# Self-attention heads begin after six projected pieces instead of seven, six query pieces beside the steps, one more output projection behind them

### What is the reference?

```python
# x: (512, 1024); H=16 heads of 64, HKV=4 key heads; causal over 512 tokens
x = x + xattn(layernorm(x), ctx)          # 8192 cached keys, before the change's stage
h = layernorm(x)                          # input of the self-attention
q = h @ Wq + h @ q_A @ q_B
k = h @ Wk + h @ k_A @ k_B
v = h @ Wv + h @ v_A @ v_B
q, k = rms_norm(q), rms_norm(k)           # per head
q, k = rope(q, cos, sin), rope(k, cos, sin)
q = q * q_gain
attn = softmax(causal(q @ k.T * HD ** -0.5))
y = attn @ v
vn = v / max(norm(v), 1e-12)
y_out = y - sum(y * vn) * vn
x = x + y_out @ Wproj + y_out @ p_A @ p_B
x = x + moe_ffn(layernorm(x))             # after the change's stage
```

### What was edited?

The constant `AHEAD` goes from 7 to 6, so piece 6, which is (1, 1), is projected beside the first steps. Everything that is counted from it moves by three steps, and of the outputs only 0 to 4 lie beside steps; output 5 is projected behind them, and `third_norm(1)` with half of the statistics goes behind them too. Before the heads, weight piece 3 is split ahead of the low-rank product's copy, and pieces 4 and 5 are split before all but the first of the pieces are copied, squared and rotated.

```diff
--- before.py
+++ after.py
@@ -408,10 +408,10 @@
 MAXC = (2 * T - 16) // P + 16
 
 ORDER = ((0, 0), (0, 1), (0, 2), (0, 3), (1, 0), (2, 0), (1, 1), (2, 1), (1, 2), (1, 3), (2, 2), (2, 3))
-AHEAD = 7
+AHEAD = 6
 FILLED = PIECES - AHEAD
 TAKEN = [3 * i + 3 for i in range(FILLED)]
-PIECE_SLOTS = {5: 5, 6: 9, 7: 13, 8: 19, 9: 25, 10: 31, 11: 37}
+PIECE_SLOTS = {5: 5, 6: 13, 7: 19, 8: 25, 9: 31, 10: 37, 11: 43}
 ROWS_SLOTS = {8: 28, 9: 30, 10: 40, 11: 42, 12: 55, 13: 57}
 FILL_PARTS = (((0, 1), (2,)), ((3, 4), (5,)), ((6,), (7,)))
 
@@ -548,7 +548,7 @@
             return by_heads(row, i)[:, :, k * 32:(k + 1) * 32]
 
         def piece_bank(i):
-            return bank[:, (2, 3, 4, 5, 7, 6, 4)[i] if i < AHEAD else FILL_BANK, :]
+            return bank[:, (2, 3, 4, 5, 7, 6)[i] if i < AHEAD else FILL_BANK, :]
 
         def turn_bank(i):
             return bank[:, i % 2 if i < 5 else Y_BANK, :]
@@ -712,8 +712,6 @@
                                    ALU.pow).then_inc(s["vnorm"], 1)
                 root(5)
                 turn_by_sin(5)
-                root(6)
-                turn_by_sin(6)
                 for st in range(3, UNITS + 4):
                     if st % 2 == 0 and st >= 4:
                         part_along((st - 4) // 2)
@@ -723,11 +721,11 @@
                         root(AHEAD + TAKEN.index(st))
                     if st - 1 in TAKEN:
                         turn_by_sin(AHEAD + TAKEN.index(st - 1))
-                    if st == 20:
+                    if st == 23:
                         tables()
-                    if st == 24:
+                    if st == 27:
                         ln.rstd(pool, 2, mean_var, rstd, consts, 0)
-                    if st == 30:
+                    if st == 33:
                         ln.rstd(pool, 2, mean_var, rstd, consts, 1)
                         pool.wait_ge(s["xt_ready"], 4 * TB - 2)
                         pool.memset(f32(F["rw_pair"]), 0.0).then_inc(d["consts_done"], 1)
@@ -841,7 +839,7 @@
                     if 2 <= i < 5:
                         pe.wait_ge(s["qk_read"], i - 1)
                     if i == 5:
-                        pe.wait_ge(s["piece_copied"], AHEAD)
+                        pe.wait_ge(s["piece_copied"], TB)
                     for k in range(4):
                         mm = pe.transpose(turn_bank(i)[:, k * P:(k + 1) * P],
                                           piece_row(i)[:, k * P:(k + 1) * P], ident[:, :])
@@ -867,9 +865,6 @@
                 project_low(5)
                 turn_piece(0)
                 turn_piece(1)
-                pe.wait_ge(s["piece_copied"], 3)
-                project(1, 1, 0, DB, piece_bank(6))
-                project_low(6)
                 turn_piece(2)
                 turn_piece(3)
                 turn_piece(4)
@@ -1000,6 +995,7 @@
                 pe.wait_ge(s["y_done"], UNITS)
                 turn_y(4 * TB - 2)
                 turn_y(4 * TB - 1)
+                output(5, 0, DB)
                 turn_xn(0)
                 turn_xn(1)
                 output(6, 0, DB)
@@ -1124,21 +1120,18 @@
                 for n in range(4, 8):
                     xt_hi(n)
                 weights_hi(2)
+                weights_hi(3)
                 act.wait_ge(s["lr_ready"], 1)
                 act.wait_ge(b["pv_ready"], STEPS)
                 act.activation(lr_hi[:, :], bank[:, 6, :], ACT.Copy).then_inc(s["lr_hi"], 1)
-                weights_hi(3)
+                weights_hi(4)
                 take_piece(0)
-                take_piece(1)
-                weights_hi(4)
-                take_piece(2)
-                take_piece(3)
                 weights_hi(5)
-                take_piece(4)
+                for i in range(1, 5):
+                    take_piece(i)
                 take_piece(5)
                 for i in range(4):
                     turned_piece(i)
-                copy_piece(6)
                 turned_piece(4)
 
                 def slot(k):
@@ -1157,12 +1150,10 @@
                         pt_act(st - 1)
                     if st < UNITS:
                         exps(st)
-                    if st == 0:
-                        square_piece(6)
                     if st in TAKEN:
                         square_piece(AHEAD + TAKEN.index(st))
                     slot(2 * st + 1)
-                    for w, turn in ((6, 10), (7, 11), (8, 16), (9, 17)):
+                    for w, turn in ((6, 13), (7, 14), (8, 19), (9, 20)):
                         if st == turn:
                             weights_hi(w)
 
@@ -1435,25 +1426,20 @@
                 dve.tensor_scalar(B_m[:, :, :], f32(B_m[:, :, :]), stack_mask[:, 4:5], None,
                                   ALU.mult).then_inc(s["table_split"], 1)
                 dve.tensor_scalar(gain[:, :], gain[:, :], float(HD) ** -0.5, None, ALU.mult).then_inc(s["gained"], 1)
+                weights_lo(3)
                 dve.wait_ge(s["lr_hi"], 1)
                 dve.wait_ge(b["y_cleared"], 16)
                 dve.scalar_tensor_tensor(lr_s[:, :], f32(lr_hi[:, :]), stack_mask[:, 0:1], bank[:, 6, :],
                                          ALU.mult, ALU.add).then_inc(s["lr_lo"], 1)
                 dve.tensor_tensor(lr_lo[:, :], bank[:, 6, :], f32(lr_hi[:, :]), ALU.subtract).then_inc(s["lr_lo"], 1)
-                weights_lo(3)
                 dve.wait_ge(s["gained"], 1)
+                weights_lo(4)
+                weights_lo(5)
                 turn_by_cos(0)
-                turn_by_cos(1)
-                rotate(0)
-                weights_lo(4)
-                turn_by_cos(2)
-                rotate(1)
-                turn_by_cos(3)
-                rotate(2)
-                weights_lo(5)
-                rotate(3)
+                for i in range(1, 5):
+                    turn_by_cos(i)
+                    rotate(i - 1)
                 unit_values()
-                turn_by_cos(4)
                 rotate(4)
 
                 def slot(k):
@@ -1462,8 +1448,8 @@
                             xt_lo(n)
 
                 for st in range(UNITS + 2):
-                    if st >= 19 and st % 3 == 1:
-                        add_out((st - 19) // 3)
+                    if st >= 22 and st % 3 == 1:
+                        add_out((st - 22) // 3)
                     slot(2 * st)
                     if st < UNITS:
                         maxima(st)
@@ -1482,26 +1468,25 @@
                     if st == 1:
                         rotate(5)
                         unit_values_2()
-                    if st == 2:
-                        turn_by_cos(6)
-                    if st == 3:
-                        rotate(6)
                     if st - 1 in TAKEN:
                         turn_by_cos(AHEAD + TAKEN.index(st - 1))
                     if st - 2 in TAKEN:
                         rotate(AHEAD + TAKEN.index(st - 2))
-                    for w, turn in ((6, 10), (7, 12), (8, 16), (9, 18)):
+                    for w, turn in ((6, 13), (7, 14), (8, 19), (9, 21)):
                         if st == turn:
                             weights_lo(w)
-                    if st >= 20 and st % 3 == 2:
-                        half_stats((st - 20) // 6, (st - 20) // 3 % 2)
-                    if st in (27, 33):
-                        third_norm((st - 27) // 6)
+                    if st >= 23 and st % 3 == 2:
+                        half_stats((st - 23) // 6, (st - 23) // 3 % 2)
+                    if st == 29:
+                        third_norm(0)
                 dot(15)
                 take_along(15)
-                add_out(5)
+                add_out(4)
                 xt_lo(4 * TB - 2)
                 xt_lo(4 * TB - 1)
+                half_stats(2, 0)
+                third_norm(1)
+                add_out(5)
                 half_stats(2, 1)
                 for n in range(4):
                     xn_lo(n)
```

### Where does the old version spend its time?

One profiled execution on the slowest core, in us unless ns is written; L12 is line 12 of the kernel. 1 busy time (PEld: TensorE's weight loads), 2 busy tenths in 40 slices (PEclk: granted clock), 3 DMA queues, 4 the chain that ended last, 5 costly groups with the idle time before them and its releaser, 6 DMA issues. The chain is left out here.

```text
span 1461.8 us, 18196 instructions
## 1 busy us (share of the span) xinstructions
PE 1416.0 (97%) x6676; PEld 1156.6 (79%) x6676; DVE 844.9 (58%) x1232; ACT 529.3 (36%) x947; POOL 203.7 (14%) x264
## 2 busy tenths in 40 slices
PE   7999999999999999999999999799998999998998
PEld 6888788888888888888888888676777888877786
DVE  5564455555454545555454556578765576765655
ACT  3222322322233222322223212565432436665561
POOL 3000100000000000000000000555211022122132
PEclk9999999999999999999999999999999899999999
DMA  7353643333333333333333322201100566876766
GB/s 255 144 201 116 264 161 112 116 108 114 130 109 114 108 123 121 115 108 109 134 108 114 110 94 87 87 1 59 34 1 1 179 224 234 287 270 213 269 224 216
DMA packets 43486, 203.64 MB, mean 139 GB/s; under 512 B 5232, under 2 KB 5296, under 8 KB 31984
## 3 DMA queue, kind: packets, MB, share of 16 engines
q1 hardware_dynamic: 30016, 152.32, 29.8%
q0 software_dynamic: 9568, 36.35, 7.8%
q10 hardware_dynamic: 3840, 14.16, 2.4%
HBM read 182.36 MB, written 20.45 MB: 139 GB/s over the span
## 5 line engine op out<-in xcount | busy, mean ns | idle before, releaser
L32 PE MATMUL banks<-V_hi,b_PT_hi 128*128 128x512 f32 x512 | 205.6, 401 | 0.0
L32 PE MATMUL banks<-K_hi,QT_hi 128*128 128x512 f32 x512 | 199.9, 390 | 2.5 <-PEq L157 2.5
L34 PE MATMUL banks<-V_hi,b_PT_lo 128*128 128x512 f32 x512 | 200.2, 391 | 0.0
L1024 ACT ACTIVATE b_PT_hi<-banks 128x512 fp32r<-128x512 f32 x64 | 38.4, 599 | 446.5 <-PE banks L757 446.5
L34 PE MATMUL banks<-K_hi,QT_lo 128*128 128x512 f32 x512 | 200.0, 391 | 0.0
L33 PE MATMUL banks<-K_lo,QT_hi 128*128 128x512 f32 x512 | 199.9, 390 | 0.0
L33 PE MATMUL banks<-V_lo,b_PT_hi 128*128 128x512 f32 x512 | 199.6, 390 | 0.0
L1249 DVE TENSOR_TENSOR b_scores<-banks,b_scores 128x512 f32<-128x512 f32 x64 | 44.2, 691 | 203.4 <-PE banks L34 203.4
L642 POOL DMA_DIRECT2D b_scores<-mask x60 | 32.3, 539 | 640.8 <-PE banks L757 622.9
L2183 DVE TENSOR_TENSOR e_lo<-e_raw,e_hi 128x1024 fp32r<-128x1024 f32 x80 | 94.8, 1230 | 42.0 <-ACT e_hi L2019 40.9
L32 PEld LDWEIGHTS banks<-K_hi,QT_hi 128*128 128x128 f32 x512 | 96.5, 189 | 22.9 <-issue 2.9
(11 more groups left out here) (327 smaller groups left out, 2764.9 us busy)
## 6 DMA issues: line engine op xcount, KB each, us to landing
raw<-kv SPq DMA_DIRECT2D x60, 1024.0 KB, 4.7
e_raw<-w_up SPq DMA_DIRECT2D x40, 512.0 KB, 5.3
e_raw<-w_down SPq DMA_DIRECT2D x40, 512.0 KB, 6.1
b_scores<-mask POOLq DMA_DIRECT2D x64, 256.0 KB, 2.9
d_s_raw<-shared_w SPq DMA_DIRECT2D x32, 512.0 KB, 5.0
raw<-xattn_w SPq DMA_DIRECT2D x11, 1024.0 KB, 4.8
y_dram<-c_zeros ACTq DMA_DIRECT2D x1, 6656.0 KB, 28.1
raw<-attn_w SPq DMA_DIRECT2D x6, 1024.0 KB, 4.7
```

The source lines that it names most:

```text
L32: pe.matmul(out, lhs_hi, rhs_hi, start=first, stop=False)
L34: return pe.matmul(out, lhs_lo, rhs_hi, start=False, stop=last)
L1024: act.activation(PT_hi[:, u % 2, :], T_ps[:, u % 2, :], ACT.Copy).then_inc(b["pt_hi"], 1)
```

### How fast was the old version?

| | before |
|---|---|
| time, median of 3 runs | 1456.71 us |
| lowest and highest | 1453.94 and 1459.86 us |
| profiled execution, its own time | 1463.41 us |
| its span in the profile | 1461.8 us |
| mean granted TensorE clock | 0.988 |
| TensorE busy | 1416.0 us, 97% |
| VectorE busy | 844.9 us, 58% |
| ScalarE busy | 529.3 us, 36% |
| GpSimd busy | 203.7 us, 14% |

### Faster or slower?

| | before | after |
|---|---|---|
| time, median of 6 runs | 1456.28 us | 1465.59 us |
| lowest and highest | 1453.94 and 1460.78 us | 1463.74 and 1467.43 us |
| profiled execution, its own time | 1463.41 us | 1465.50 us |
| its span in the profile | 1461.8 us | 1463.9 us |

The account below looks back on a forecast made before the run. TensorE, busy for 97% of the span, was taken as the bound, so only its gaps and slow matmuls could pay. The terms -8.7 + 5.6 + 2 + 1 came to nearly 0, giving 1456.5 us, range 1452 to 1461 us.

Parts of the forecast that it names:

- The end of the last projection that the heads need: Ahead of the heads: splitting weights first takes some 9 to 10 us off query piece (2, 0), ending near 929.5 us.
- The start of the heads: Heads still wait for piece 4's rotation, its GpSimd chain starting later; they begin at about 940.3 us, 8.7 us sooner.
- The low clock at the first steps: First matmuls of the heads: TensorE has stood nearly idle for 10 us, so they run at the low clock, +2 us.
- The output behind the steps: Piece (1, 1) moves beside the steps and pushes one output of the same size behind them, fully exposed: +5.6 us.
- The meeting of weight splits, pieces and output rows on VectorE: Value norms' power and piece 5's root hold VectorE in step 0; splits and a piece meet in 13, 14: about +1 us.
- The sum: All terms together, -8.7 + 5.6 + 2 + 1, said to be nearly 0, so 1456.5 us.
- The strongest way to end slower: VectorE's splits and rotations stall TensorE in steps 13 to 15 and 19, its clock falls: 1465 us; slower by over 0.5%: 0.07.

### Why was the prediction wrong?

The main cause: taking a query piece out ahead of the heads brought them forward by nothing once the weights were split first, while the output projection that it displaced is paid in full behind the steps, and the shifted schedule adds stalls inside them. With the new order of the splits alone, the heads began 49.7 us after the first transposes of the self-attention (which no edit touches), and the kernel took 0.9968 of the time before. With the piece taken out as well they began 49.8 us after that mark, and the time was 1.0053. The move so costs about 12 us on top of the splits (0.0085 x 1457), and 11.5 us in the traces up to the end of the attention, the last block of the router's products. Alone, with the old order of the splits, the move made the kernel 1.0066 of the time before: it brought the heads forward by 3.8 us and lost 3.9 us in the steps and 7.8 us behind them.

- The end of the last projection that the heads need, query piece (2, 0), forecast for 929.5 us instead of 939.4: right, 929.6 us. Both waits for weights (2.81 and 4.53 us) are gone.
- The start of the heads, forecast as 8.7 us sooner at 940.3: the mechanism was right, since the rotation of piece 4, the first query piece, sets it, but the size was 6.2 us. That rotation ended at 940.9 us, not 939: VectorE's rotation of piece 3 took 1.80 us beside GpSimd's sine instead of 0.75, and the norms of the values stood between the two. Then TensorE's transposes ran at half the clock (1.11 instead of 0.63 us). The prediction named this chain, and yet it did not ask what the piece would cost if it stayed: TensorE idles from 929.6 us on for most of the time, and a piece of 5.6 us fits in. So the gain that it set against the cost of the move belonged to the splits, which win it without the move.
- The low clock at the first steps, forecast at +2 us: right. Step 0 took 4.9 us instead of 2.7, at a granted clock of 0.50.
- The output behind the steps, forecast at +5.6 us: the stretch from the last score products to the end of the attention grew by 7.7 us. The output itself is 5.5 us (24 matmuls at 0.227 us); the wait for the last output rows grew from 1.99 to 2.68 us, and after it the clock fell, for about 1.5 us more (7.7 - 5.5 - 0.7, an estimate). With six of its eight blocks left out that stretch was 4.8 us shorter.
- The meeting of weight splits, pieces and output rows on VectorE, forecast at about +1 us: this is the step that failed most. From step 1 to step 31 the steps took 147.3 us instead of 143.5, +3.8 us. The prediction counted VectorE's work in steps 0, 13 and 14 but put no price on the fall of the clock that can follow a wait. It took step 19 only as part of its way to end slower. The kernel before had one long step of this kind (step 12, 8.1 us), the changed one has two (step 14 with 8.7 us, step 20 with 9.3 us). With the output rows of tile 1 turned three steps later, step 20 took 5.1 us and the steps 3.4 us less.
- The sum, "nearly 0", was +7.6 us in the trace and +7.7 us in the ratio. Of the difference, 2.5 us come from the start of the heads, 2.8 from steps 1 to 31, 2.1 from behind the steps and 0.2 from step 0. The strongest way to end slower, 1465 us by stalls in steps 13 to 15 and 19 with another fall of the clock, is close to what came (1465.59 us); it had been given too small a chance (0.07 for slower by over 0.5%). That its number is so close is in part luck: it put the whole loss on these stalls, and they make up half of it.

Why VectorE was late in steps 14 and 20 is seen in its timeline in the changed kernel (here step 20, which begins at 1030.97 us; step 14 has the same order):

```profile
1029.79 0.69 DVE L1295 TENSOR_TENSOR c_piece<-c_piece,c_ms 128x512 f32<-128x512 f32 x1
1030.52 0.69 DVE L1298 TENSOR_TENSOR c_cosp<-c_piece,c_cos 128x512 f32<-128x512 f32 x1
1031.13 2.81 DVE L1215 TENSOR_TENSOR K_lo<-raw,K_hi 128x2048 fp32r<-128x2048 f32 x1
1033.86 0.68 DVE L1283 TENSOR_TENSOR V_lo<-banks,V_hi 128x512 fp32r<-128x512 f32 x1
1034.46 0.42 DVE L1340 TENSOR_TENSOR banks<-banks,c_causal 128x256 f32<-128x256 f32 x1
```

The split of the weights (`K_lo`) stands in VectorE's order ahead of the rows' low part and of the maxima of the next step. The turned rows share a PSUM bank with the product of the values, so TensorE's product of the values waits for the first, until 1034.69 us; ScalarE's exponentials wait for the second. Beside it GpSimd works on the sine of the same piece:

```profile
1030.56 3.96 POOL L663 TENSOR_TENSOR c_sq<-c_piece,c_sin 128x256 f32<-128x256 f32 x2 [0.83 <-DVE c_piece L1295]
```

Each lengthens the other: the split takes 2.81 instead of 2.29 us, the two sine products 3.96 instead of 1.92 us. The Trainium skill (SBUF — State Buffer, section "SBUF: two separate sides") states that VectorE and GpSimd share one pair of ports as an exclusive lock, which a VectorE operation with two SBUF inputs takes against a GpSimd operation that reads SBUF. The trace agrees in that both are lengthened here. But the overlap is not what is new: in the kernel before, a split of the same size took 2.82 us beside such a sine (3.98 us) at 989.10 us, with no rows' low part behind it (VectorE and GpSimd in the kernel before):

```profile
989.10 2.82 DVE L1224 TENSOR_TENSOR K_lo<-raw,K_hi 128x2048 fp32r<-128x2048 f32 x1
988.54 3.98 POOL L663 TENSOR_TENSOR c_sq<-c_piece,c_sin 128x256 f32<-128x256 f32 x2 [0.62 <-DVE c_piece L1304]
```

What stays open is the feed-forward behind the attention, whose instructions didn't change and which took 324.2 to 329.7 us in the eight profiled executions. With the last turn of rows moved behind the output, the attention ended 2.4 us sooner than in the changed kernel (counted from the start of the self-attention) and the time was no better (1.0059); with six blocks of the output left out it ended 6.1 us sooner and the medians differ by 2.4 us only. In both, the clock fell at the start of the feed-forward, where it had stayed high in the changed kernel. The three profiles without this fall have the three shortest feed-forwards (324.2 to 324.4 us), the five with it took 325.3 to 329.7 us. That this fall takes gains back fits all eight, but it was not tested by itself, and how often it comes in the timed runs is not known. Nor is the length of step 20 one number: it took 9.3 us in the changed kernel and 7.7 us in two others that are the same up to there.

### What carries over to other kernels?

Before taking work out of the stretch ahead of a pipeline, find the chain that opens the pipeline and ask whether the work lies on it. Work under a chain of other engines is free there and costs its full length wherever it surfaces; here the reorder alone won 4.7 us, and the move that came with it lost about 12. When a schedule is shifted by whole steps, shift everything that shared those steps, or check each pair that now meets: a 2 us wait costs more than 2 us when the TensorE clock falls behind it. Before reading a difference of a few microseconds between two profiles, compare them at a mark ahead of the change: here such a mark lay up to 2.8 us apart, as much as some of the effects.

### What did the runs show of the hardware?

A single wait of about 2 us was enough for TensorE's clock to fall, but the same wait did not always do it. In the changed kernel matmuls ran at 1.2 GHz for about 3.4 us behind waits of 2.48 us (step 14), 1.99 us (step 20) and 2.68 us (ahead of the last turn of the output rows). In two kernels with the same instructions up to the end of the steps, the same wait of 1.99 us in step 20 left the clock at 1.00, and the step took 7.7 us instead of 9.3. The same wait of 2.68 us left it at 1.00 in the kernel with six blocks of the output behind it left out: the eight transposes behind the wait took 1.06 us instead of 1.94. In the kernel before, a wait of 1.99 us ahead of this turn did not lower it, while it fell in step 12 behind two waits of 0.80 and 0.79 us. The Trainium skill (TensorE: Matmul & The Clock Gate, section "What's actually happening") says that the low clock is the default and activity releases it; the trace agrees, with 0.50 granted from 936 to 946 us, when TensorE was busy for 5.44 of these 10 us.

Removing one wait does not remove the fall for certain. In the kernel with the output ahead of the last turn of rows, another wait of 2.02 us came at 1117 us; the clock stayed at 1.00 there and fell at the start of the feed-forward instead, where it had stayed high in the changed kernel. In the kernel with the rows of tiles 0 and 1 turned later it fell at both places.
